# Projections as seven block products in a stage of their own, spilled to HBM, before the attention

## The chip, the cores and the metric

One core of one Trainium2 chip runs the kernel. The metric is device time in microseconds of a whole execution; three runs of the kernel before took 895.08, 895.60 and 896.56 us. One core has five instruction queues that run side by side and meet only through semaphores: TensorE (PE, matmuls and transposes; its weight loads are shown apart as PEld), VectorE (DVE), ScalarE (ACT), GpSimd (POOL) and SyncE (SP, which here issues all DMAs).

## What is computed

A gated cross-attention block with a mixture-of-experts FFN over 8 sequences of 128 tokens and 512 features, all FP32. The part that the change touches:

```
x = rmsnorm(layernorm(x), ln_weight)                  # 8 x 128 x 512
q = x @ w_q.T ; k = ctx @ w_k.T ; v = ctx @ w_v.T     # each (1024 x 512) @ (512 x 4096), 32 heads of 128
score = softmax(where(mask, q k^T + position_bias, -inf))
attn  = score @ v                                     # per sequence and head, 128 x 128 x 128
x = x + tanh(g0) * (hidden + attn @ w_out.T)          # (1024 x 4096) @ (4096 x 512)
x = x + tanh(g1) * ffn(layernorm(x))                  # base product 512 x 512, top 2 of 8 low-rank experts
```

## The kernel before, in words

Large products run as three matmuls in a reduced-precision FP32 type: each operand is a rounded part (`_hi`, made by ACT) and a remainder (`_lo`, made by GpSimd or DVE), and `product` issues hi*hi, hi*lo, lo*hi over chunks of 128 features (lines 910 to 912). Scores, attention and transposes are plain FP32 matmuls.

The program walks over heads. In step h TensorE projects k and q of head h+1 (`project_qk`, 48 matmuls of 512 columns), makes its scores (`make_scores`, L984) and attends with head h (`attend`, L1012); every fourth step projects v of the next four heads (`project_v`, 96 matmuls), every second step the output of two heads (`project_out`). ACT copies projections out of PSUM (L464, L488), rounds weights (L452) and takes the exponentials (L532). GpSimd makes the remainders of the weights (`make_lo`, L351), adds mask and position bias (L375) and scales the probabilities (L386). DVE adds the bias to the scores, takes the maxima and turns the probabilities in 32 x 32 blocks (`turn_probs`, L748), except in the first and last head, where TensorE does (L996). SP loads four weight pieces of 256 KB a step (L312 to L318) when the remainders of the step before are made, and the position bias (L325).

The order of every queue is written out by hand; a queue waits in order at each `wait_ge`.

## Time and profile before

| | |
|---|---|
| runs | 895.08, 895.60, 896.56 us, median 895.60 |
| span of the profiled execution | 895.4 us (its own time beside the span is not given) |
| mean granted TensorE clock | 0.996 of full speed |
| busy: PE, DVE, ACT, POOL | 98%, 63%, 40%, 39% |
| moved by DMA | 44.29 MB, 49 GB/s over the span |

The span runs from the first to the last instruction. Matmuls are pipelined: the duration of one (0.39 us) overlaps the next, so the distance between starts is the price of one in a stream. In the timeline each row is an instruction, or equal ones merged (xN), with start and duration in us; in brackets stands idle time before it and what ended it.

### The profile page before, as it was taken

How to read it: one execution, taken by the hardware profiler on the slowest of the kernel's cores; microseconds unless marked ns; L12 is line 12 of the kernel's file. 1: busy time of each engine (PE TensorE's matmuls, PEld its weight loads, DVE VectorE, ACT ScalarE, POOL GpSimd, SP SyncE). 2: the span in 40 equal slices, each digit the busy share in tenths (PEclk: the TensorE clock that was granted, in tenths of full speed). 3: DMA queues.
4: the chain of work that ended last, by engine and by line, in shares of the span. 5: the costliest groups of instructions: out<-in, count | busy, mean ns of one | idle time of the engine just before them, and what ended most of it. 6: DMA issues, size and time to landing. Idle time of an engine off the chain costs nothing.

```text
span 895.4 us, 13418 instructions
## 1 busy us (share of the span) xinstructions
PE 877.2 (98%) x4386; PEld 735.7 (82%) x4386; DVE 560.4 (63%) x1380; ACT 354.6 (40%) x987; POOL 345.3 (39%) x318
## 2 busy tenths in 40 slices
PE   8899999999999999999999999999999999999998
PEld 6787888878888788878888788888888788887886
DVE  6868683477627683386824775286843878259664
ACT  5545351525314352344415253152614353155342
POOL 1444460445215441244505361244502544063466
PEclk9999999999999999999999999999999999999999
DMA  8202110111102030111101111031201111001001
GB/s 304 98 27 75 51 51 4 48 54 50 51 1 75 24 97 3 47 50 50 53 0 50 50 50 50 0 97 29 70 3 47 50 50 53 0 25 49 1 36 60
DMA packets 27868, 44.29 MB, mean 49 GB/s; under 512 B 3264, under 2 KB 7488, under 8 KB 27840
## 3 DMA queue, kind: packets, MB, share of 16 engines
q1 hardware_dynamic: 27840, 43.94, 14.8%
q8 instruction: 15, 0.25, 0.1%
q14 instruction: 13, 0.11, 0.0%
HBM read 41.83 MB, written 2.10 MB: 49 GB/s over the span
## 4 chain that ended last, share of the span: by engine, by line
issue 49%; PE 19%; POOL 17%; DVE 10%; ACT 2%; DMA 1%; SPq 1%; POOLq 1%; DVEq 0%
PE proj L910 5%; DVE probsT L748 5%; PE proj L911 5%; PE proj L912 5%; POOL probs L386 3%; POOL full_bias L375 3%; POOL wv_lo L351 3%; POOL wq_lo L351 3%; POOL wk_lo L351 2%; ACT probs L532 2%; POOL wo_lo L351 1%; DMA acc<-in_x 1%; PE attended L1012 1%; DVE acc L683 1%; PE score L984 1%
## 5 line engine op out<-in xcount | busy, mean ns | idle before, releaser
L748 DVE STREAM_TRANSPOSE probsT<-probs 32x128 f32<-32x128 f32 (+1 forms) x736 | 252.6, 343 | 18.3 <-POOL probs L386 8.1
L762 DVE TENSOR_TENSOR acc<-proj,acc 128x512 f32<-128x512 f32 x120 | 82.3, 691 | 140.3 <-PE proj L912 140.3
L386 POOL TENSOR_TENSOR probs<-probs,prob_scale 128x512 f32<-128x512 f32 x64 | 66.7, 1042 | 259.8 <-DVE prob_scale L735 257.6
L351 POOL TENSOR_TENSOR wo_lo<-stage,wo_hi 128x512 fp32r<-128x512 f32 x30 | 38.9, 1298 | 238.3 <-ACT wo_hi L452 238.3
L488 ACT ACTIVATE kT<-proj 128x512 f32<-128x512 f32 x64 | 38.3, 599 | 207.1 <-PE proj L912 205.4
L721 DVE TENSOR_TENSOR probs<-score,full_bias 128x512 f32<-128x512 f32 x64 | 43.9, 686 | 114.5 <-PE score L984 114.0
L532 ACT ACTIVATE probs<-probs,neg_max 128x128 f32<-128x128 f32 x256 | 99.4, 390 | 33.3 <-DVE neg_max L727 31.9
L910 PE MATMUL proj<-wo_hi,attn_hi 128*128 128x512 f32 x240 | 97.6, 407 | 5.3 <-DVE acc L762 4.2
L910 PE MATMUL proj<-wv_hi,ctxT_hi 128*128 128x512 f32 x256 | 101.3, 396 | 1.5 <-DVE wv_lo L635 0.8
L910 PE MATMUL proj<-ctxT_hi,wk_hi 128*128 128x512 f32 x256 | 101.4, 396 | 0.0
L911 PE MATMUL proj<-wv_lo,ctxT_hi 128*128 128x512 f32 x256 | 100.0, 391 | 0.0
L912 PE MATMUL proj<-wv_hi,ctxT_lo 128*128 128x512 f32 x256 | 99.9, 390 | 0.0
L911 PE MATMUL proj<-ctxT_lo,wk_hi 128*128 128x512 f32 x256 | 99.8, 390 | 0.0
L912 PE MATMUL proj<-xT_hi,wq_lo 128*128 128x512 f32 x256 | 99.8, 390 | 0.0
L910 PE MATMUL proj<-xT_hi,wq_hi 128*128 128x512 f32 x256 | 99.7, 389 | 0.1
L912 PE MATMUL proj<-ctxT_hi,wk_lo 128*128 128x512 f32 x256 | 99.7, 389 | 0.0
L911 PE MATMUL proj<-xT_lo,wq_hi 128*128 128x512 f32 x256 | 99.6, 389 | 0.0
L912 PE MATMUL proj<-wo_hi,attn_lo 128*128 128x512 f32 x240 | 95.3, 397 | 0.0
L911 PE MATMUL proj<-wo_lo,attn_hi 128*128 128x512 f32 x240 | 95.3, 397 | 0.0
L488 ACT ACTIVATE qT<-proj 128x512 f32<-128x512 f32 x64 | 38.3, 599 | 103.8 <-PE proj L912 103.8
L375 POOL TENSOR_TENSOR full_bias<-mask_bias,pos_bias 128x1024 f32<-128x1024 f32 x32 | 76.7, 2398 | 0.0
L464 ACT ACTIVATE v<-proj 128x512 f32<-128x512 f32 x56 | 33.5, 598 | 96.7 <-PE proj L912 96.7
(158 smaller groups left out, 1557.4 us busy)
## 6 DMA issues: line engine op xcount, KB each, us to landing
stage<-in_w_v SPq DMA_DIRECT2D x32, 256.0 KB, 2.8
stage<-in_w_k SPq DMA_DIRECT2D x32, 256.0 KB, 3.5
stage<-in_w_q SPq DMA_DIRECT2D x32, 256.0 KB, 4.1
stage<-in_w_o SPq DMA_DIRECT2D x32, 256.0 KB, 2.6
v<-in_ctx SPq DMA_DIRECT2D x8, 256.0 KB, 7.1
acc<-in_x SPq DMA_DIRECT2D x2, 1024.0 KB, 9.4
pos_bias<-in_bias SPq DMA_DIRECT2D x32, 64.0 KB, 1.8
out_dram<-acc SPq DMA_DIRECT2D x8, 256.0 KB, 2.0
```

The costliest lines, as they stand in the source:

```text
L351: pool.tensor_tensor(lo, raw, hi.bitcast(F32), ALU.subtract).then_inc(lo_made, 1)
L375: pool.tensor_tensor(full_bias[:, :, :], mask_bias[:, :, :], pos_bias[:, p, :].unsqueeze(1).broadcast_to([P, B, P]), ALU.add).then_inc(bia ...
L386: pool.tensor_tensor(probs[:, a:b, :], probs[:, a:b, :], prob_scale[:, a:b].unsqueeze(2).broadcast_to([P, HALF, P]), ALU.mult).then_inc(pr ...
L464: act.activation(v[:, t, :], proj[t % 2][:, :], ACT.Copy).then_inc(v_copied, 1)
L488: act.activation((kT, qT)[k][:, half * BANK:(half + 1) * BANK], proj[half][:, :], ACT.Copy).then_inc(qk_copied, 1)
L532: ins = act.activation(probs[:, b, :], probs[:, b, :], ACT.Exp, bias=neg_max[:, b:b + 1], scale=1.0, accum_out=sums[:, b:b + 1])
L721: dve.tensor_tensor(probs[:, a:b, :], score[half][:, :].rearrange("p (b k) -> p b k", b=HALF), full_bias[:, a:b, :], ALU.add).then_inc(sco ...
L748: ins = dve.transpose(probsT[cols:cols + Q, a:b, rows:rows + Q], probs[rows:rows + Q, a:b, cols:cols + Q])
L762: dve.tensor_tensor(acc[:, t, :], proj[t % 2][:, :], acc[:, t, :], ALU.add).then_inc(out_added, 1)
L910: pe.matmul(to, lh, rh, start=(start and i == 0), stop=False)
L911: pe.matmul(to, lh, rl, start=False, stop=False)
L912: ins = pe.matmul(to, ll, rh, start=False, stop=(stop and i == n - 1))
```

## The change

A first stage makes all of v, k and q. Each is a product of a 1024 x 512 by a 512 x 4096 matrix; it is cut into four groups of 1024 columns (12 groups: v 0 to 3, k 4 to 7, q 8 to 11), and each group, as a product of 2 x 2 blocks, is made by seven block products instead of eight. The weight sums are made by GpSimd, four per group over 1024 columns (`sum_p5`, `sum_p7`, `sum_p6`, `sum_p3`), the token sums by DVE, once for ctx and once for x. The steps run in the order P1, P2, P6, P5, P7, P4, P3; each is four products ("places") of six matmuls of 512 columns. P1, P6, P7 and P4 add up in the PSUM banks `chain`, P2, P5 and P3 in `extra`; ACT keeps the sums on the way (`kept_p1`, `kept_u2`), ACT and DVE make the four result blocks c11, c22, c21, c12, and SP stores them to scratch tensors in HBM (`v_scr`, `k_scr`, `q_scr`, 16 MB each).

A second stage walks over the heads. SP loads k and q of a head (two buffers each), v (three buffers, a 128-column slice of a 512-column row) and the head's piece of the output weights. TensorE turns all probabilities, eight transposes a head set between the out matmuls, and ACT copies them out. The output product of a group of 2 or 4 heads ("turn", `TURNS`) is made during the next turn, spread over its heads. The FFN at the end keeps its order; `acc` is loaded from x again after the first stage, and GpSimd begins the sums in it.

The core of the diff:

```diff
-            def project_qk(h, j):
-
-                p = (j + 1) % 2
-                for k in range(2):
-                    pe.wait_ge(lo_made, split_k(h) + k)
...
-                        project_half(h, p, k, half)
...
-                project_qk(h + 1, j)
-                if is_first(h):
-                    turn_probs(h)
-                for half in range(2):
-                    make_scores(h + 1, half)
-                    attend(h, j, half)
...
+GROUPS = 12
+V_GROUPS = 4
+X_FIRST = 8
+STEPS = 7
+PLACES = 4
+PER_GROUP = STEPS * PLACES
...
+TURNS = (2, 2, 4, 4, 4, 4, 4, 4, 2, 2)
...
+        k_scr = nc.dram_tensor("k_scr", (H, P, T), F32).ap()
+        q_scr = nc.dram_tensor("q_scr", (H, P, T), F32).ap()
+        v_scr = nc.dram_tensor("v_scr", (H // 4, P, B, 4 * P), F32).ap()
...
+        w_from = [w_raw[A11], w_raw[A12], w_raw[A11], w_sum, w_raw[A21], w_raw[A22], w_raw[A12]]
+        t_from = [t_raw[B11], t_raw[B21], t_sum[1], t_sum[0], t_raw[B12], t_raw[B21], t_raw[B22]]
...
+            def load_kq(h):
+                p = h % 2
+                if h >= 2:
+                    sp.wait_ge(scores_made, 2 * (h - 2) + 2)
+                sp.dma_start(kT[p][:, :], k_scr[h, :, :]).then_inc(kq_loaded[p], 16)
+                sp.dma_start(qT[p][:, :], q_scr[h, :, :]).then_inc(kq_loaded[p], 16)
...
+            def load_v(h):
+                if h >= 3:
+                    sp.wait_ge(attn_made, 2 * (h - 3) + 2)
+                at = slice((h % 4) * P, (h % 4 + 1) * P)
+                sp.dma_start(v[h % 3][:, :, :], v_scr[h // 4, :, :, at]).then_inc(v_loaded[h % 3], 16)
...
+            def load_bias(h):
+                p = h % 2
+                if h >= 2:
+                    sp.wait_ge(bias_made, h - 1)
+                sp.dma_start(pos_bias[p][:, :], bias[h, :, :]).then_inc(bias_loaded[p], 16)
...
+            def load_piece(n):
+                p = n % 2
+                kind, i = split[n]
+                if n >= 2:
+                    sp.wait_ge(piece_lo_made, n - 1)
+                src = w_o[i, :, :] if kind == "head" else w_base[i, :, :] if i < C else w_b
+                sp.dma_start(wo_raw[:, p, :], src).then_inc(piece_loaded[p], 16)
...
+                if g == GROUPS - 1:
+                    for i in range(STEPS):
+                        sp.wait_ge(w_lo_made[i], GROUPS)
+                        sp.wait_ge(t_lo_made[i], 1 if i == S_P1 else 2)
+                    wait_stored(X_FIRST)
+                    for h in range(2):
+                        load_kq(h)
+                        load_bias(h)
+                        load_v(h)
+                        load_piece(h)
+                    load_v(2)
+                    sp.dma_start(b_base_sb[:, :], b_base.partition_broadcast(P)).then_inc(base_bias_loaded, 16)
...
+            sp.dma_start(acc[:, :, :], x.rearrange("b p d -> p b d")).then_inc(acc_loaded, 16)
+            wait_stored(GROUPS - 1)
+            sp.dma_start(ag[:, :, :], w_ag.rearrange("p (c n) -> p c n", c=C)).then_inc(ag_loaded, 16)
+            next_piece = 2
+            for h in range(H):
+                if h + 2 < H:
+                    load_kq(h + 2)
+                    load_bias(h + 2)
+                while next_piece < len(split) and next_piece <= pieces_at(h)[-1] + 2:
+                    load_piece(next_piece)
+                    next_piece += 1
+                if h + 3 < H:
+                    load_v(h + 3)
...
+            def sum_p5(g):
+                pool.wait_ge(w_loaded[A21], 16 * (g + 1))
+                pool.wait_ge(w_loaded[A22], 16 * (g + 1))
+                if g > 0:
+                    pool.wait_ge(w_lo_made[S_P5], g)
+                pool.tensor_tensor(w_sum[:, :], w_raw[A21][:, :], w_raw[A22][:, :], ALU.add).then_inc(w_summed[0], 1)
...
+            def sum_p6(g):
+                pool.wait_ge(w_lo_made[S_P1], g + 1)
+                pool.wait_ge(w_summed[1], g + 1)
+                pool.tensor_tensor(w_raw[A11][:, :], w_raw[A11][:, :], w_sum[:, :], ALU.add).then_inc(w_summed[2], 1)
...
+            for g in range(GROUPS):
+                make_lo(g, S_P4)
+                if g == 3:
+                    pool.wait_ge(ln_chain, 1)
+                    pool.tensor_tensor(rstd[:, :], var_eps[:, :], half_neg[:, :], ALU.pow).then_inc(ln_pow, 1)
...
+                if g + 1 < GROUPS:
+                    sum_p5(g + 1)
+                    sum_p7(g + 1)
+                    make_lo(g + 1, S_P1)
+                    sum_p6(g + 1)
+                    make_lo(g + 1, S_P2)
+                    sum_p3(g + 1)
...
+            def make_c21(g, t):
+                i = t % ACT_RING
+                act.wait_ge(products, prod(g, S_P4, t))
+                uses = (PLACES * g + t) // ACT_RING
+                if uses > 0:
+                    act.wait_ge(act_stored[i], 16 * uses)
+                act.activation(act_out[i][:, :], chain[t][:, :], ACT.Copy, scale=-1.0).then_inc(c21_made, 1)
...
+            def make_c11(g, t):
+                dve.wait_ge(products, prod(g, S_P2, t))
+                dve.wait_ge(p1_kept, placed(g, t))
+                to = out_place(g, t)
+                dve.tensor_tensor(to, extra[t][:, :], kept_p1[t][:, :], ALU.add).then_inc(c11_made, 1)
...
+            def product(g, i, t, to, start):
+                for c in range(2):
+                    if g == 0 and i == S_P1 and t == 0:
+                        pe.wait_ge(first_w_lo, c + 1)
+                        pe.wait_ge(first_t_lo, c + 1)
+                    ins = three(to, *operands(g, i, t, c), start=start and c == 0, stop=c == 1)
+                ins.then_inc(products, 1)
...
+            for g in range(GROUPS):
+                forms_made(g, S_P1)
+                for t in range(PLACES):
+                    if g > 0:
+                        pe.wait_ge(c21_made, placed(g - 1, t))
+                    product(g, S_P1, t, chain[t][:, :], True)
...
+                forms_made(g, S_P6)
+                for t in range(PLACES):
+                    pe.wait_ge(p1_kept, placed(g, t))
+                    product(g, S_P6, t, chain[t][:, :], False)
...
+                forms_made(g, S_P5)
+                for t in range(PLACES):
+                    pe.wait_ge(c11_made, placed(g, t))
+                    product(g, S_P5, t, extra[t][:, :], True)
...
+                forms_made(g, S_P4)
+                for t in range(PLACES):
+                    pe.wait_ge(u3_kept, placed(g, t))
+                    product(g, S_P4, t, chain[t][:, :], False)
+                forms_made(g, S_P3)
+                for t in range(PLACES):
+                    pe.wait_ge(c22_made, placed(g, t))
+                    product(g, S_P3, t, extra[t][:, :], False)
...
+            def make_scores(h, half):
+                p = h % 2
+                pe.wait_ge(kq_loaded[p], 32 * (h // 2 + 1))
+                if h == 0:
+                    pe.wait_ge(c21_made, placed(GROUPS - 1, half))
+                else:
+                    pe.wait_ge(scores_biased, 2 * (h - 1) + half + 1)
...
+            for h in range(2):
+                make_scores(h, 0)
+                make_scores(h, 1)
+            for b in range(B):
+                turn_one(0, b)
+            for h in range(H):
+                before, after = tiles_at(h)
+                if h + 2 < H:
+                    make_scores(h + 2, 0)
+                for n, t in before:
+                    put_out_next(n, t)
+                attend(h, 0)
+                if h + 2 < H:
+                    make_scores(h + 2, 1)
+                todo = [(h + 1, b) for b in range(B)] if h + 1 < H else []
+                for n, t in after:
+                    todo = put_out_next(n, t, todo)
+                for head, b in todo:
+                    turn_one(head, b)
+                attend(h, 1)
```

SP's queue, one head of the loop before: the four pieces of a step, then the bias.

```order
L312 DMA stage<-in_w_o 128x512 [waits lo_made]
L315 DMA stage<-in_w_v 128x512
L317 DMA stage<-in_w_k 128x512
L318 DMA stage<-in_w_q 128x512
L325 DMA pos_bias<-in_bias 128x128 [waits bias_made]
```

SP's queue, two heads of the loop after: keys, queries and bias of a head, a piece of output weights, v of the head after it.

```order
L318 DMA kT0<-k_scr 128x1024 [waits scores_made]
L319 DMA qT0<-q_scr 128x1024
L331 DMA pos_bias0<-in_bias 128x128 [waits bias_made]
L339 DMA wo_raw<-in_w_o 128x512 [waits piece_lo_made]
L325 DMA v1<-v_scr 128x8x128 [waits attn_made]
L318 DMA kT1<-k_scr 128x1024 [waits scores_made]
L319 DMA qT1<-q_scr 128x1024
```

No load of keys and queries stood in the loop before; after, each pair stands behind a load of v that waits for `attn_made`.

TensorE's queue before, one head: scores and attention between the projections of k and q and the output.

```order
L984 MATMUL score0<-kT,qT 128x128 [waits scores_biased]
L984 MATMUL score0<-kT,qT 128x128 x3
L1012 MATMUL attended0<-probsT,v 128x128 [waits attn_lo_made,probs_turned]
L1012 MATMUL attended0<-probsT,v 128x128 x3
L984 MATMUL score1<-kT,qT 128x128 [waits scores_biased]
L984 MATMUL score1<-kT,qT 128x128 x3
L1012 MATMUL attended1<-probsT,v 128x128 [waits attn_lo_made,probs_turned]
L1012 MATMUL attended1<-probsT,v 128x128 x3
L910 MATMUL proj0<-wo_hi,attn_hi 128x512 [waits qk_copied,lo_made]
```

TensorE's queue after, from the end of one head's turn into the next (chain0 and chain1 are the score banks, chain2 and chain3 the attention's, extra0 an out bank):

```order
L1218 MATMUL chain3<-probsT0,v2 128x128 [waits attn_lo_made,v_loaded2,probsT_copied]
L1218 MATMUL chain3<-probsT0,v2 128x128 x3
L1193 MATMUL chain0<-kT1,qT1 128x128 [waits scores_biased,kq_loaded1]
L1193 MATMUL chain0<-kT1,qT1 128x128 x3
L1232 MATMUL extra0<-wo_hi1_0,attn_hi1_0 128x512 [waits piece_lo_made,attn_lo_made,out_added]
L1235 MATMUL extra0<-wo_lo1_0,attn_hi1_0 128x512
```

The scores of the head two further on follow the attention directly, and wait for `kq_loaded`.

GpSimd's queue after, in the first stage: what it makes between two groups (w_lo5, w_lo0 and w_lo1 are remainders, the others weight sums).

```order
L462 TENSOR_TENSOR w_lo5<-w_raw3,w_hi5 128x1024 [waits w_hi_made5]
L433 TENSOR_TENSOR w_sum<-w_raw2,w_raw3 128x1024 [waits w_lo_made3,w_loaded3,w_loaded2]
L443 TENSOR_TENSOR w_raw2<-w_raw0,w_raw2 128x1024 [waits w_summed_p5,w_loaded0]
L462 TENSOR_TENSOR w_lo0<-w_raw0,w_hi0 128x1024 [waits w_hi_made0]
L450 TENSOR_TENSOR w_raw0<-w_raw0,w_sum 128x1024 [waits w_summed_p7,w_lo_made0]
L462 TENSOR_TENSOR w_lo1<-w_raw1,w_hi1 128x1024 [waits w_hi_made1]
L456 TENSOR_TENSOR w_raw1<-w_raw1,w_raw0 128x1024 [waits w_summed_p6,w_lo_made1]
```

And before, for one head:

```order
L351 TENSOR_TENSOR wo_lo<-stage,wo_hi 128x512 [waits hi_made]
L351 TENSOR_TENSOR wv_lo<-stage,wv_hi 128x512 [waits hi_made]
L351 TENSOR_TENSOR wk_lo<-stage,wk_hi 128x512 [waits hi_made]
L351 TENSOR_TENSOR wq_lo<-stage,wq_hi 128x512 [waits hi_made]
L386 TENSOR_TENSOR probs<-probs,prob_scale 128x512 [waits scale_made]
L386 TENSOR_TENSOR probs<-probs,prob_scale 128x512 [waits scale_made]
```

The weight remainders of the projections move into the first stage, as seven 1024-column operations a group with the four sums.

## Rows read from the trace of the kernel before

**Rows 1.** The page: busy time by engine, and its costliest group.

```profile
PE 877.2 (98%) x4386; PEld 735.7 (82%) x4386; DVE 560.4 (63%) x1380; ACT 354.6 (40%) x987; POOL 345.3 (39%) x318
...
L748 DVE STREAM_TRANSPOSE probsT<-probs 32x128 f32<-32x128 f32 (+1 forms) x736 | 252.6, 343 | 18.3 <-POOL probs L386 8.1
```

**Rows 2.** Waits: who waited for whom, total us, times, longest us.

```profile
POOL probs L386 <- DVE prob_scale L735: 257.6, 41, 15.3
...
PEld proj L910 <- DVE acc L762: 7.2, 7, 1.4
```

**Rows 3.** Timeline of PE, matmuls of 512 columns in a stream.

```profile
29.10 0.39 PE L910 MATMUL proj<-wv_hi,ctxT_hi 128*128 128x512 f32 x1
...
33.88 0.39 PE L910 MATMUL proj<-wv_hi,ctxT_hi 128*128 128x512 f32 x1
```

**Rows 4.** Timeline of PE, transposes, scores and attention of 128 columns.

```profile
62.03 1.04 PE L996 MATMUL turned<-ident,probs 128*128 128x128 f32 x8
62.90 1.06 PE L984 MATMUL score<-kT,qT 128*128 128x128 f32 x8
63.79 1.06 PE L1012 MATMUL attended<-probsT,v 128*128 128x128 f32 x8
```

**Rows 5.** Groups by line and shape: count, busy us, mean ns, idle before.

```profile
L910 PE MATMUL proj<-ctxT_hi,wk_hi 128*128 128x512 f32 x256 | 101.4, 396 | 0.0
...
L375 POOL TENSOR_TENSOR full_bias<-mask_bias,pos_bias 128x1024 f32<-128x1024 f32 x32 | 76.7, 2398 | 0.0
...
L386 POOL TENSOR_TENSOR probs<-probs,prob_scale 128x512 f32<-128x512 f32 x64 | 66.7, 1042 | 259.8 <-DVE prob_scale L735 257.6
...
L351 POOL TENSOR_TENSOR wk_lo<-stage,wk_hi 128x512 fp32r<-128x512 f32 x34 | 44.3, 1302 | 3.9 <-ACT wk_hi L452 3.7
...
L452 ACT ACTIVATE wk_hi<-stage 128x512 fp32r<-128x512 f32 x34 | 21.2, 624 | 0.0
```

**Rows 6.** Timeline of PE, the first projecting matmul.

```profile
5.75 0.50 PE L910 MATMUL proj<-wv_hi,ctxT_hi 128*128 128x512 f32 x1 [0.20 <-DVE ctxT_lo L640]
```

**Rows 7.** DMA issues: count, KB each, median us from issue to landing.

```profile
stage<-in_w_q SPq DMA_DIRECT2D x32, 256.0 KB, 4.1
...
pos_bias<-in_bias SPq DMA_DIRECT2D x32, 64.0 KB, 1.8
```

**Rows 8.** Windows: busy time by engine, granted clock, DMA share, GB/s.

```profile
391.00:398.00 7.00, 6.51 (x42) 5.22 (x40) 6.52 (x15) 4.25 (x18) 0.56 (x1) 1.00 0.43 150
```

**Rows 9.** Waits of SP's own queue.

```profile
SPq L312 <- POOL wq_lo L351: 405.1, 31, 33.8
```

**Rows 10.** Timeline of SP, and of POOL around its releasing instruction.

```profile
391.59 0.33 SPq L312 DMA_DIRECT2D stage<-in_w_o  x1
...
393.02 0.38 SPq L318 DMA_DIRECT2D stage<-in_w_q  x1
...
414.80 1.30 POOL L351 TENSOR_TENSOR wq_lo<-stage,wq_hi 128x512 fp32r<-128x512 f32 x1
...
416.27 0.33 SPq L312 DMA_DIRECT2D stage<-in_w_o  x1
```

**Rows 11.** Windows of PE: busy time, granted clock, DMA share, GB/s.

```profile
26.00:27.00 1.00, 1.00 (x6) 0.50 0.00 0
...
29.00:30.00 1.00, 1.00 (x5) 1.00 0.00 0
...
407.00:407.50 0.50, 0.50 (x4) 1.00 0.40 116
```

**Rows 12.** Timeline of PE around its longest standstill.

```profile
21.88 0.39 PE L912 MATMUL proj<-wv_hi,ctxT_lo 128*128 128x512 f32 x1
24.95 1.46 PE L929 MATMUL turned<-ident,full_bias 128*128 128x128 f32 x8 [2.68 <-DVE full_bias L669]
...
27.77 0.78 PE L910 MATMUL proj<-wv_hi,ctxT_hi 128*128 128x512 f32 x1
```

**Rows 13.** Timeline of PE, the first matmul of the end.

```profile
837.71 0.48 PE L910 MATMUL proj<-wo_hi,attn_hi 128*128 128x512 f32 x1
```

More of the change, by code:

```diff
@@ L56 @@
 MASKED = -1e30
[L57 removed]
+BANK = 512
 WARM_UP = 9
[L59 to L82 removed]
@@ new lines, in pieces_at, with attn_place, tiles_at @@
+        def pieces_at(h):
+            n = piece_of_head[h]
+            return [n, n + 1] if n + 1 < len(split) and split[n + 1][0] == "last" else [n]
+        def attn_place(h):
+            p, j = TURN_OF[h] % 2, h - FIRST_OF[TURN_OF[h]]
+            return attn_hi[p][j], attn_lo[p][j]
+        def tiles_at(h):
+            n = TURN_OF[h]
+            if n == 0:
+                return [], []
+            each = B // TURNS[n]
+            a = (h - FIRST_OF[n]) * each
+            tiles = [(n - 1, t) for t in range(a, a + each)]
+            return tiles[:each // 2], tiles[each // 2:]
```

1311 lines of the change are left out of this document (716 added, 595 removed).

## Prediction, made before the changed kernel was run

> **What bounds the kernel now.** I read the page's busy line first: TensorE is busy 877.2 of 895.4 us and no other engine reaches 64% [rows 1]. Then the waits: TensorE's largest for another engine sums to 7.2 us (its weight loads, for DVE's adds), while GpSimd alone waits 257.6 us for one of its operands [rows 2]. So TensorE's instruction stream is the time, and its price list is short. A 512-column matmul starts 0.2276 us after the last one: 21 steps between the two rows shown, 4.78 us [rows 3]. A 128-column pass (scores, attention, transposes alike) starts about 0.11 us after the last: eight transposes 0.87 us, eight score passes 0.89 us [rows 4]. The four score matmuls of a half show as eight passes there, so scores and attention take 16 passes each a head, the eight transposes of a head 8.
>
> The execution's span is 895.4 us and the median of the runs 895.6, so the sum is made in span and needs no correction.
>
> **What the change takes from TensorE and gives it.** The projections take 2304 matmuls now (nine groups of 256, one shown [rows 5]) and 12 x 7 x 24 = 2016 after: 288 x 0.2276 = 65.5 us less. The transposes of the probabilities move from DVE to TensorE: 240 more, 240 x 0.109 = 26 us. DVE loses 252.6 us of transposes [rows 1], worth nothing by itself, since TensorE hardly waits for them. On matmuls alone that is 895.4 - 65.5 + 26 = 856 us. The rest is waits, so I lay the new program out in four stretches.
>
> **First stage: 475 us.** 2016 x 0.2276 = 458.8, and 32 transposes of x 3.5. Real matmuls start at about 5.8 us, as now [rows 6]: the first operands are 256 KB each in both. Group 0 has no group before it to hide its operands. Its third step needs a weight sum that GpSimd reaches after two half remainders, one 1024-column remainder and three 1024-column sums. GpSimd's prices are 1.30 us for a 512-column remainder (2.6 for 1024) and 2.40 us for a 1024-column add [rows 5]: from about 10.6 us (estimate: the second step's weights have landed behind 1.5 MB of loads, and ACT has rounded the first operands and these), 2.6 + 3 x 2.4 give 20.4, ACT's rounding (0.62 per 512 columns [rows 5]) and DVE's remainder 23. TensorE has finished its two steps of 5.5 us by 18.8. With smaller waits of this kind I take 7 us. In later groups the same chain (17 us of GpSimd, 17 of ACT) runs most of a group, 38 us, ahead, and an eviction (0.6 us on ACT) has at least three products of 1.37 us before its bank is needed. I see no wait there and cost those edits at nothing; if that cover went, each us would count twelve times. Bounds: 465 (no wait in group 0) and 500 (2 us in each group, a transfer's latency [rows 7], where ACT's two output buffers are short).
>
> **Between the stages: 20 us.** The loads for heads 0 to 2 (4.4 MB) are issued some 9 us before the first stage's last matmul, once the last c22 is stored. Behind them on the same queue stand the last stores (2 MB), x again (2 MB), the gate matrix and keys and queries of head 2 (1.3 MB). 9.7 MB at the rate of busy queues (1.05 MB in 0.43 x 7.0 us, 348 GB/s [rows 8]) are 28 us, less 9, plus 1.6 us of latency: 20. Only then can the scores of head 2 run, which stand first in the head loop. Bounds: 13 (head 0's softmax chain alone) and 26.
>
> **Head loop, the deciding stretch: 579 us.** TensorE's own work is 1240 passes x 0.11 = 137 us and 720 matmuls x 0.2276 = 164 us, 301 in all. The wait is new. In each turn SP issues v of head h+3 only after both halves of head h have attended, because v has three buffers. SP's queue waits in order: it spent 405.1 us before L312 for GpSimd [rows 9]. Behind v stand keys and queries of head h+3, whose own condition was met a head earlier. And the scores of head h+3 are TensorE's next instruction after the attention that released v. Nothing is left on TensorE to cover the transfer; the turn's out tiles, transposes and attention all stand behind the waiting score.
>
> The price of one wait: 0.17 us from the releasing engine's end to the issue (GpSimd ends at 416.10, SP issues at 416.27 [rows 10]); then v, k and q, 512 KB each. The nearest rows are the four 256 KB loads that SP issues together: the last is issued 1.43 us after the first [rows 10] and lands 4.1 us later [rows 7], 5.5 us for 1 MB. Of these 3.0 us are transfer (0.43 x 7.0 [rows 8]); the 64 KB bias load, which moves in 0.2 us, lands in 1.8 [rows 7], so 1.6 are latency. v is cut into rows of 512 B, as that bias load is: 64 KB kept the queues busy 0.40 x 0.5 = 0.20 us [rows 11], so 512 KB take 1.6 to 1.8. Latency 1.6, v 1.8, k and q 3.0 make 6.4; with the burst's gaps between transfers ((5.5 - 1.6) / 3.0 = 1.3) 7.8. I take 7.0, near the middle, and with both semaphores 7.3 us a turn. Bounds 6.7 and 8.1.
>
> After such a wait the clock falls. In the trace TensorE stood still from 22.3 to 24.95 us [rows 12]; the granted clock then read 0.50 (1.2 GHz), and 1.00 (2.4 GHz) again from 29 us on [rows 11]. 16 transposes and 3 matmuls took from 24.95 to 29.10 us [rows 3, 12], 4.15 us instead of 16 x 0.109 + 3 x 0.228 = 2.43: 1.7 us lost. The Trainium skill ("TensorE: Matmul & The Clock Gate", section "HAM oscillation — how this bites in real kernels") says that a loop whose matmuls wait for a DMA in each turn starts each turn at the low clock. By that rule every one of the 29 waits pays the row's 1.7 us, 49 us; were the fall an affair of the start alone, the sum would be 58 us below mine. The standstill is longer here than in the trace, so the fall comes before the work and not into it: I take 2.0 us. Bounds: 0, and a burst wholly at 1.2 GHz, 24 x 0.455 + 40 x 0.176 - 10.0 = 8.0 us (twice the matmul's step; 16 transposes from 24.95 to 27.77 [rows 12]).
>
> This happens in the turns 1 to 29: 29 x (7.3 + 2.0) = 270 us. Two light turns at the start, without out tiles, go by GpSimd's chain instead (bias add 2.40, two scalings of 1.04 [rows 5]), and GpSimd's start of the sums (eight passes over 512 columns) delays one turn: 8 us more. Within a turn of some 19 us ACT's, DVE's and GpSimd's 6 us each lie hidden. 301 + 270 + 8 = 579.
>
> The Trainium skill ("DMA: Bandwidth & Descriptors", section "Anatomy of one DMA — SWDGE (gpsimd) path") fits a DMA of another issue path as 2.0 us + bytes / 436e3. For 1.57 MB that is an estimate of 5.6 us, and the total would be about 1090; but for this kernel's 1.05 MB it gives 4.4 where the rows show 5.5, and the rows decide.
>
> **End: 57 us**, as now: the last out tiles and the FFN keep their chain, which starts at 837.71 of 895.4 us [rows 13].
>
> **Sum.** 475 + 20 + 579 + 57 = 1131 us, 26% slower. Without the 270 us it would be 861, near the 856 of the first count.
>
> **Rivals.**
> Loads in time (faster): if keys and queries of head h+3 are in place when the attention of head h ends, TensorE runs on and the time is 1131 - 270 = 861 us, 4% faster. It decides from the point where the transfer is issued 7 us before the end of a turn. For it: their own condition is met a head earlier. Against it: the order on SP's queue and its long in-order waits [rows 9]. 9%.
> The clock stays low: each burst runs at 1.2 GHz to its end, 8.0 instead of 2.0 us, 1131 + 29 x 6.0 = 1305 us. For it: in the trace the level came back only after 4 us of work. Against it: it did come back, during work of the same kind [rows 11], and a burst here has 10 us. 6%.
> The first stage waits for stores: 2 us in each group, 24 us, 1155. For it: the c21 stores stand behind a 512 KB load on SP's queue, and ACT has two buffers for them. Against it: their bank is not needed for another 5 us. 10%, inside the range.
>
> **Numbers.** Forecast, the waits in series at about my prices: 75%. Its range comes from the bounds: the wait at 6.7 and the clock at 0.3 give 1131 - 29 x 2.3 = 1064, a quicker change of stages 10 to 20 less, so 1045; the wait at 8.1 and the clock at 4 give 1131 + 29 x 2.8 = 1212, some us more elsewhere, so 1225. With the store rival inside, 1045 to 1225 leaves out the faster rival, the low clock and thin tails, about 2 in 10. About 0.2% is what a measurement can tell from no change. Faster is the first rival, 9%; within 0.2% needs a chance meeting of terms, 1%; slower 90%.
>
> **What would show it.** Right: in the head loop TensorE's idle time stands before the score matmuls with the load of k or q as releaser, some 29 times 7 us; SP waits for the attention; turns repeat every 19 to 20 us; the granted clock dips in each; the first stage runs 38.3 us a group with TensorE full. Wrong: turns of 10 us with the loads landed before the scores (then SP's order does not bind), or a first stage well beyond 475 us.

## The result, and the profile after

The changed kernel takes 1182.28 us (median of 4 runs, 1179.87 to 1185.98) beside 895.81 us of the kernel before on the same chip: a ratio of 1.319, 95% interval 1.316 to 1.322. The prediction was 1131 us, with 1045 to 1225 as its range. The profiled execution took 1180.75 us with a span of 1179.0; the four stretches of the prediction are read in that span.

The page of the changed kernel first: busy time by engine, the granted clock in 40 slices, and the costliest group. They answer to [rows 1].

```profile
PE 910.9 (77%) x4338; PEld 764.9 (65%) x4338; DVE 455.5 (39%) x778; ACT 425.3 (36%) x1043; POOL 458.3 (39%) x317
...
PEclk8899999999999999966777677787787778787999
...
L1193 PE MATMUL chain<-kT,qT 128*128 128x128 f32 x512 | 99.3, 357 | 225.7 <-DMA qT<-q_scr 225.7
```

TensorE, 98% busy before, is at 77%, and from slice 18 (which begins at 501 us) to slice 37 its clock is at six to eight tenths on average. The costliest group is no longer a long instruction but the idle time in front of a short one. The waits say the same, for TensorE and for SP's own queue; they answer to [rows 2, 9].

```profile
POOL full_bias L501 <- DMA pos_bias<-in_bias: 320.9, 30, 25.5
...
PE chain L1193 <- DMA qT<-q_scr: 225.7, 31, 10.5
```

```profile
SPq L339 <- POOL wo_lo L517: 457.2, 31, 21.8
...
SPq L325 <- PE chain L1218: 63.7, 27, 4.1
```

SP waits in two places of a turn: at L339 (a piece of w_o, which needs GpSimd's remainder) and behind it at L325 (v, which needs the attention). GpSimd's wait for a bias, in the first fence, looks like a large number of an engine off the path. The experiments come back to it.

One turn on TensorE's timeline, that in which head 4 attends: the scores of head 6, the last attention of the turn, and the scores of head 7, which open the next. The passes answer to [rows 3, 4].

```profile
600.82 2.08 PE L1193 MATMUL chain<-kT,qT 128*128 128x128 f32 x8 [6.97 <-DMA qT<-q_scr]
...
609.94 1.06 PE L1218 MATMUL chain<-probsT,v 128*128 128x128 f32 x8
618.77 2.08 PE L1193 MATMUL chain<-kT,qT 128*128 128x128 f32 x8 [7.78 <-DMA qT<-q_scr]
```

SP's timeline in the same turn answers to [rows 10]:

```profile
609.48 0.33 SPq L339 DMA_DIRECT2D wo_raw<-in_w_o  x1
611.02 0.53 SPq L325 DMA_DIRECT2D v<-v_scr  x1
611.60 0.66 SPq L318 DMA_DIRECT2D kT<-k_scr  x1
612.29 0.43 SPq L319 DMA_DIRECT2D qT<-q_scr  x1
612.77 0.43 SPq L331 DMA_DIRECT2D pos_bias<-in_bias  x1
```

The attention ends at 611.0 and v is issued at 611.02, keys, queries and the bias right behind it; the scores start when queries are there, 7.75 us later. In 27 of the 29 turns v is issued about 0.03 us after the attention. Eight score passes then take 2.08 us where they took 1.06 [rows 4]. The fine windows of that turn say why (columns: TensorE's busy time, granted clock, DMA share, GB/s); they answer to [rows 8, 11].

```profile
600.50:601.00 0.50, 0.18 (x1) 0.50 0.00 0
...
606.50:607.00 0.50, 0.50 (x7) 0.95 0.00 0
...
612.50:613.00 0.50, 0.00 (x0) 1.00 0.53 160
...
614.00:614.50 0.50, 0.00 (x0) 0.50 1.45 373
```

The turn begins at 0.50 (1.2 GHz) and is at 0.95 and above from 606.5 on, 5.7 us after its first pass. While TensorE stands still the clock falls back to 0.50; from 614 to 617 us the queues move 344 to 385 GB/s.

For the sums, windows over the head loop and over the end (busy time of PE, PEld, DVE, ACT and POOL, then clock, DMA share, GB/s):

```profile
519.96:1120.57 600.61, 379.92 (x1961) 327.84 (x1961) 189.06 (x375) 184.87 (x642) 197.62 (x138) 0.78 0.29 95
...
1120.57:1179.00 58.43, 52.71 (x275) 42.60 (x273) 36.30 (x138) 18.73 (x41) 33.18 (x73) 1.00 0.10 37
```

And the first stage, by the rows in which TensorE waited (they answer to [rows 6, 12]); the last row is the first score:

```profile
6.45 0.47 PE L1106 MATMUL chain<-w_hi,t_hi 128*128 128x512 f32 x1 [0.58 <-DVE t_lo L795]
8.25 0.47 PE L1106 MATMUL chain<-w_hi,t_hi 128*128 128x512 f32 x1 [0.87 <-DVE t_lo L795]
29.60 0.79 PE L1106 MATMUL chain<-w_hi,t_hi 128*128 128x512 f32 x1 [10.88 <-DVE w_lo L800]
51.87 0.77 PE L1106 MATMUL chain<-w_hi,t_hi 128*128 128x512 f32 x1 [4.03 <-ACT kept_p L640]
70.01 0.50 PE L1106 MATMUL chain<-w_hi,t_hi 128*128 128x512 f32 x1 [1.85 <-ACT act_out L648]
...
344.30 0.50 PE L1106 MATMUL chain<-t_hi,w_hi 128*128 128x512 f32 x1 [2.21 <-ACT act_out L648]
...
494.08 1.95 PE L1193 MATMUL chain<-kT,qT 128*128 128x128 f32 x16
```

The stretches beside the prediction: first stage 494.1 us (475), between the stages 25.9 (20), head loop 600.6 (579), end 58.4 (57); together 1179.0 (1131). In the head loop TensorE is busy 379.9 us and idle 220.7. Of the idle time 29 waits before scores make 225.7 - 10.5 - 0.7 = 214.5 us (the two taken off lie ahead of the loop), 7.40 us each. Of the busy time 301 us were work at full clock in the prediction, and 79 us came on top, 2.7 us a turn. The expectations below count all of it as the price of the low clock, which is a little too much. Laid over the granted clock, 144 us of TensorE's busy time in the loop ran at 1.2 GHz; at full clock that work takes half as long, so the low clock costs 72 us, 2.5 us a turn. The other 7 us are TensorE's own work: 308 us at full clock, not 301. The loop of the last kernel below, reckoned in the same way, has 307.

### The profile page after: what moved, and what is told of

Same layout as the page of the kernel before. It is cut to its first block, busy times and chain, and to the rows that moved or that the text cites. A ratio compares the mean times of both kernels' runs of the same rounds, so it can differ in the third digit from the quotient of the medians.

```text
span 1179.0 us, 12542 instructions
## 1 busy us (share of the span) xinstructions
PE 910.9 (77%) x4338; PEld 764.9 (65%) x4338; DVE 455.5 (39%) x778; ACT 425.3 (36%) x1043; POOL 458.3 (39%) x317
## 4 chain that ended last, share of the span: by engine, by line
PE 64%; DMA 18%; POOL 6%; SPq 4%; DVE 4%; issue 3%; ACT 1%; DVEq 0%; POOLq 0%; ACTq 0%
DMA qT<-q_scr 14%; PE chain L1193 7%; PE chain L1106 6%; PE chain L1108 6%; PE chain L1107 6%; PE extra L1232 6%; PE extra L1235 6%; PE extra L1238 6%; PE extra L1106 5%; PE extra L1108 5%; PE extra L1107 5%; PE chain L1218 5%; PE extra L1205 2%; SPq L318 2%; SPq L325 1%
## 5 line engine op out<-in xcount | busy, mean ns | idle before, releaser
L1193 PE MATMUL chain<-kT,qT 128*128 128x128 f32 x512 | 99.3, 357 | 225.7 <-DMA qT<-q_scr 225.7
L1193 PEld LDWEIGHTS chain<-kT,qT 128*128 128x128 f32 x512 | 87.9, 259 | 232.0 <-DMA qT<-q_scr 232.0
L501 POOL TENSOR_TENSOR full_bias<-mask_bias,pos_bias 128x1024 f32<-128x1024 f32 x32 | 75.5, 2359 | 324.7 <-DMA pos_bias<-in_bias 320.9
L462 POOL TENSOR_TENSOR w_lo<-w_raw,w_hi 128x1024 fp32r<-128x1024 f32 x35 | 85.9, 2455 | 161.7 <-ACT w_hi L602 161.7
L1232 PE MATMUL extra<-wo_hi,attn_hi 128*128 128x512 f32 x240 | 120.9, 504 | 0.0
L1235 PE MATMUL extra<-wo_lo,attn_hi 128*128 128x512 f32 x240 | 115.3, 480 | 0.0
L1238 PE MATMUL extra<-wo_hi,attn_lo 128*128 128x512 f32 x240 | 113.2, 472 | 0.0
L1106 PE MATMUL chain<-t_hi,w_hi 128*128 128x512 f32 x256 | 100.1, 391 | 2.2 <-ACT act_out L648 2.2
L1107 PE MATMUL chain<-t_lo,w_hi 128*128 128x512 f32 x256 | 99.7, 389 | 0.0
L1108 PE MATMUL chain<-t_hi,w_lo 128*128 128x512 f32 x256 | 99.6, 389 | 0.0
L1106 PE MATMUL extra<-t_hi,w_hi 128*128 128x512 f32 x192 | 74.7, 389 | 0.0
```

The lines of the kernel that those rows point to most:

```text
L462: pool.tensor_tensor(w_lo[i][:, :], w_from[i][:, :], w_hi[i][:, :].bitcast(F32), ALU.subtract).then_inc(w_lo_made[i], 1)
L501: pool.tensor_tensor(full_bias[:, :, :], mask_bias[:, :, :], pos_bias[p][:, :].unsqueeze(1).broadcast_to([P, B, P]), ALU.add).then_inc(bia ...
L1106: pe.matmul(to, lh, rh, start=start, stop=False, skip_group_check=True)
L1107: pe.matmul(to, lh, rl, start=False, stop=False, skip_group_check=True)
L1108: return pe.matmul(to, ll, rh, start=False, stop=stop, skip_group_check=True)
L1193: ins = pe.matmul(score[half][:, (b % HALF) * P:(b % HALF + 1) * P], qT[p][:, at], kT[p][:, at], start=True, stop=True)
```

## The experiments

Each ran beside the kernel before on the same chip; the medians of that kernel were 896.2 to 896.5 us. Line numbers move by a few lines from kernel to kernel. The table has each profiled run by the stretches above (ends of the first stage, of the transition, of the loop and of the span, from TensorE's timeline), so that an edit's effect can be seen where it was made. The profiled executions lie within 0.5% of the medians; e1_kq_ahead's, at 1128.6 us, is the furthest off.

| kernel | median us | first stage | to first score of the loop | head loop | end |
|---|---|---|---|---|---|
| changed kernel | 1182.3 | 494.1 | 25.9 | 600.6 | 58.4 |
| e1_kq_ahead | 1123.3 | 490.8 | 25.9 | 551.8 | 58.3 |
| e2_kq_first | 1112.5 | 492.7 | 26.3 | 532.1 | 58.4 |
| e3_busy_wait | 1130.6 | 492.7 | 25.1 | 555.0 | 58.4 |
| e4_kq2_early | 1114.6 | 491.9 | 16.5 | 545.5 | 58.4 |
| e5_all_ahead | 931.3 | 491.5 | 16.7 | 363.7 | 58.4 |
| e6_bias_ahead | 1184.2 | 493.8 | 25.6 | 606.7 | 58.4 |
| e7_sums_apart | 932.1 | 493.4 | 16.6 | 362.1 | 58.3 |
| e8_ring4 | 923.0 | 488.7 | 13.1 | 360.2 | 58.4 |
| e9_loop | 889.8 | 488.3 | 12.7 | 327.6 | 58.3 |
| e10_group0 | 884.6 | 482.1 | 14.0 | 327.1 | 58.4 |

**Keys and queries ahead of v.** (e1_kq_ahead) In SP's loop:

```
+            load_kq(2)
             for h in range(H):
+                if h + 3 < H:
+                    load_kq(h + 3)
                 if h + 2 < H:
-                    load_kq(h + 2)
                     load_bias(h + 2)
...
                 if h + 3 < H:
                     load_v(h + 3)
```

> SP issues keys and queries of head h+3 ahead of v of head h+3, so that they no longer stand behind the wait for the attention of head h. Theory (the 29 waits are made by SP's order alone, and the low clock by the waits): TensorE's idle time before the score matmuls (225.7 us in the changed kernel) falls under 20 us, the granted clock in the head loop (mean 0.78) rises over 0.95, turns take 10 us instead of 17 to 20, and the time falls by 29 x 7.4 + 79 = 294 us to about 888 us. Rival 1 (another wait takes the place: the bias or GpSimd's and DVE's softmax chain, 6 us of work on each engine but in series): turns of 13 to 15 us, 950 to 1040 us. Rival 2 (the clock falls for another reason than the wait): the idle goes, the mean clock stays at 0.78, about 967 us.

Measured: 1123.3 us, ratio 1.252 [1.250, 1.255]. The theory fell, 59 us instead of 294. The waits before the scores did go, and a wait of the same length stood in another place, before the transposes:

```profile
PE extra L1207 <- POOL probs L512: 164.7, 29, 13.9
```

The timelines of SP, GpSimd and TensorE show one round of it:

```profile
623.91 0.33 SPq L339 DMA_DIRECT2D wo_raw<-in_w_o  x1
625.24 0.53 SPq L325 DMA_DIRECT2D v<-v_scr  x1
...
626.99 0.43 SPq L331 DMA_DIRECT2D pos_bias<-in_bias  x1
```

```profile
633.36 2.34 POOL L503 TENSOR_TENSOR full_bias<-mask_bias,pos_bias 128x1024 f32<-128x1024 f32 x1 [9.47 <-DMA pos_bias<-in_bias]
635.65 2.04 POOL L512 TENSOR_TENSOR probs<-probs,prob_scale 128x512 f32<-128x512 f32 x2
639.96 1.27 POOL L519 TENSOR_TENSOR wo_lo<-wo_raw,wo_hi 128x512 fp32r<-128x512 f32 x1 [2.26 <-ACT wo_hi L717]
```

```profile
636.75 0.48 PE L1207 MATMUL extra<-ident,probs 128*128 128x128 f32 x1 [7.24 <-POOL probs L512]
```

The bias stands last on SP's queue behind a wait for the piece and a wait for the attention. It lands 6.4 us after its issue (behind v, keys and queries), GpSimd adds it in 2.3 us, and only then scales the probabilities that the transposes need, because GpSimd works in order too. Its remainder of the piece comes last, after ACT's rounding, which stands behind the exponentials of the scores with that bias, and releases SP for the next round: 623.91 to 641.25 us, 17.3 us. So a turn of the changed kernel has two closed rounds of waits side by side: attention, v, keys and queries, scores; and piece, v, bias, GpSimd's sum, maximum and exponentials, rounding, remainder, piece, with the transposes hanging on it. They share v's wait, and their lengths are close: 17.3 us for the second one here, 17 to 20 us for most turns of the changed kernel. Of the three outcomes on record rival 1 comes nearest in kind, but its turns (13 to 15 us) were too short.

**The same wait, v last behind it.** (e2_kq_first) SP waits for the attention as before, then issues keys and queries, the bias, and v.

```
+                if h > 0 and h + 2 < H:
+                    sp.wait_ge(attn_made, 2 * (h - 1) + 2)
                 if h + 2 < H:
                     load_kq(h + 2)
                     load_bias(h + 2)
+                if h > 0 and h + 2 < H:
+                    load_v(h + 2)
...
-                if h + 3 < H:
-                    load_v(h + 3)
```

> The wait for the attention of the turn before stays on SP, but keys and queries are issued first behind it and v, which the next turn does not need, after them. Theory (the wait is issue, latency and the transfer of all that stands ahead in the queues): each wait loses v's issue (0.6 us) and its transfer (1.5 to 1.8 us), so 7.4 becomes 5.3 to 5.9 us, the clock's loss of 2.7 us a turn stays, and the time is 1182 - 29 x 1.8 = 1130 us (1120 to 1140). Rival (the wait is latency of k and q alone, v beside them costs nothing): 7.4 us and 1182 us.

Measured: 1112.5 us (two runs), below the expected 1120 to 1140. A row of waits and one of TensorE's timeline:

```profile
PE chain L1195 <- DMA qT<-q_scr: 165.7, 31, 10.1
```

```profile
622.91 2.08 PE L1195 MATMUL chain<-kT,qT 128*128 128x128 f32 x8 [5.10 <-DMA qT<-q_scr]
```

Without the 10.1 and 0.6 us ahead of the loop, 29 waits make 155.0 us, 5.3 each: v's place in the queue was worth 2.1 us a wait, 60 us in all. The loop is 8.5 us shorter than those 60 explain. Most of that is the clock: TensorE is busy 369 us in this loop instead of 380, because 121 us of its work, not 144, ran at 1.2 GHz. The bias moves ahead of v with keys and queries, so the second round may get shorter at the same time; whether that is why this edit did more than the one before was not tested.

**TensorE kept busy through the wait.** (e3_busy_wait) In make_scores, ahead of the wait for keys and queries:

```
+                if h >= 3 and half == 0:
+                    for _ in range(32):
+                        pe.matmul(score[0][:, 0:P], ident[:, :], ident[:, :], start=True, stop=True)
                 pe.wait_ge(kq_loaded[p], 32 * (h // 2 + 1))
```

> Nothing of the loads changes; ahead of each waiting score TensorE multiplies the unit matrix by itself 32 times (64 passes of 128 columns, 7.0 us at 0.11 us each) into the bank that the score then overwrites: extra work that changes no result. Theory (the clock falls because TensorE stands still): idle before the scores falls from 7.4 to about 0.5 us a turn, the turn keeps the same wait from the release of v to the scores, but the granted clock stays at 1.00 in the whole turn, and the time falls by the clock's price alone, 79 us, to about 1103 us. Rival (the low clock is not made by the standstill): the clock stays at 0.5 for the first 6 us of each turn, the 64 passes take up to 14 us, and the time is 1180 to 1350 us.

Measured: 1130.6 us (two runs) instead of 1103. The clock did what was expected. The window over the head loop, and one turn on TensorE and on SP:

```profile
519.00:1070.00 551.00, 525.03 (x3796) 482.94 (x3796) 183.91 (x372) 179.06 (x642) 194.92 (x136) 0.98 0.32 104
```

```profile
652.95 1.06 PE L1221 MATMUL chain<-probsT,v 128*128 128x128 f32 x8
653.85 7.31 PE L1192 MATMUL chain<-ident 128*128 128x128 f32 x64
663.34 1.16 PE L1196 MATMUL chain<-kT,qT 128*128 128x128 f32 x8 [2.18 <-DMA qT<-q_scr]
```

```profile
654.63 0.33 SPq L339 DMA_DIRECT2D wo_raw<-in_w_o  x1
655.01 0.53 SPq L325 DMA_DIRECT2D v<-v_scr  x1
```

The mean clock of the loop goes from 0.78 to 0.98 without any change of the loads: the standstill makes the low clock, and rival 2 of the first run falls with it. But only 45.6 of the 79 us came back in the loop. The bursts, each from a waiting score to the end of that turn's attention, sum to 306.6 us instead of 363.8, which is 57.2 less. The ways from the attention to the next waiting scores sum to 11.5 us more. In the turn shown the attention ends at 654.0 and v is issued at 655.01, because SP waits until 654.63 for GpSimd's piece: the burst grew shorter, and there the second round sets the turn. That happened in three turns more than in the changed kernel, and costs 2.9 us; in 24 of the 29 turns v still follows the attention after about 0.03 us. The other 8.7 us lie between the issue of v and the scores; their cause was not traced.

**Keys and queries of head 2 ahead of the last stores.** (e4_kq2_early) Beside the edit of the first run, ahead of the c12 stores and of the load of x:

```
+                if g == GROUPS - 1:
+                    load_kq(2)
                 for t in range(PLACES):
                     sp.wait_ge(c12_made, placed(g, t))
...
+            load_bias(2)
             sp.dma_start(acc[:, :, :], x.rearrange("b p d -> p b d")).then_inc(acc_loaded, 16)
```

> As the first of these runs, and besides keys and queries of head 2 are issued ahead of the last c12 stores and its bias ahead of the 2 MB of x. Theory (between the stages the scores of head 2 wait for transfers that stand ahead in the queues): the 10.5 us idle before the first score of the head loop fall to 0 to 3 us, unless the softmax chain of head 0 sets the start (transposes at 506.8 in the changed kernel, 12.7 us after the first stage), and the time is 6 to 10 us below the first of these runs. Rival (the transition waits for the softmax chain and the stores anyway): within 3 us of the first of these runs.

Measured: 1114.6 us, ratio 1.244 [1.242, 1.246], 8.8 us below the first run, as expected. The transition shrinks from 25.9 to 16.5 us; behind it GpSimd's start of the sums (16.5 us) stands in the way of the transposes of head 2, a wait of 15.4 us.

**Only the bias ahead.** (e6_bias_ahead) Keys and queries stay behind v; the old calls in the loop remain for head 2 alone:

```
             for h in range(H):
+                if h + 3 < H:
+                    load_bias(h + 3)
...
                 if h + 3 < H:
                     load_v(h + 3)
+                    load_kq(h + 3)
```

> The other half alone: the bias is issued a head earlier and ahead of v; keys and queries stay behind v and its wait, as in the changed kernel. Theory of two loops side by side: the wait before the scores stays, 7.4 us 29 times, nothing else in a turn is late, and the time stays at 1182 us within 15. Rival (the chain through the bias is the one that sets the turn, and keys and queries only show its end): the time falls as far as with keys and queries moved, to about 1123 us or below.

Measured: 1184.2 us (two runs), no change, as the theory of two rounds has it. GpSimd's waits for a bias are gone, and TensorE's are what they were:

```profile
PE chain L1196 <- DMA qT<-q_scr: 229.0, 31, 10.3
...
POOL full_bias L504 <- DMA pos_bias<-in_bias: 37.4, 2, 25.8
```

**Both ahead.** (e5_all_ahead) In turn h, beside the edits of the run with head 2 early; these calls replace the loop's older ones:

```
+            load_bias(3)
+            load_kq(3)
             for h in range(H):
+                if h > 0 and h + 3 < H:
+                    load_bias(h + 3)
+                    load_kq(h + 3)
...
                 if h + 3 < H:
                     load_v(h + 3)
```

> The bias of head h+3 and then keys and queries of head h+3 are issued in turn h ahead of the piece of w_o and of v, a turn earlier than in the run with keys and queries of head 2 early, from which the rest is taken. New theory (two loops of waits lie side by side in a turn: v - keys and queries - scores, and piece of w_o - v - bias - GpSimd's bias sum - its scaling - transposes; with one cut, the other still sets 17 us turns): with both cut TensorE's waits for GpSimd's scaled probabilities (164 us in the run before) fall under 25 us, turns take TensorE's own 7 to 13 us, the mean clock in the head loop is over 0.95 and the time is 492 (first stage) + 16 + 301 + 20 (light turns and the 16.5 us in which GpSimd starts the sums) + 58 = 887 us (875 to 905). Rival 1 (the softmax chain itself, scores to bias sum to maximum to exponentials to scaling to transposes, is too long for a turn): turns of 13 us or more, over 980 us. Rival 2 (the clock stays low without long waits): about 930 us.

Measured: 931.3 us, ratio 1.039 [1.038, 1.041]. One half alone gives 0 us (bias), the other 59 us (keys and queries), and both (with 9 us of the transition) 251 us. The expected 887 us is missed by 44: TensorE's waits for the scaled probabilities are 34.9 us where under 25 were expected, 14.4 of them behind GpSimd's sums, and turns take 10.8 us.

**What is left in the loop.** (e7_sums_apart, e8_ring4) The first of two runs parts GpSimd's sums; the second adds two buffers to that, and counts their stores by 16 instead of 32 a group.

```
-                if h == 0:
-                    begin_sums()
+                if h < 2:
+                    begin_sums(h)
```

```
-ACT_RING = 2
+ACT_RING = 4
```

> As the run with all loads ahead; besides GpSimd starts the sums of four tiles after turn 0 and of four after turn 1, instead of all eight (16.5 us) after turn 0. Theory: the transposes of head 2, which waited 15.4 us behind it in the run with keys and queries of head 2 early, wait some 8 us less there, and the next turn takes at most a part back: 4 to 8 us below the run with all loads ahead. Rival: the wait only moves to the next turn, no difference above 2 us.

> As the run before it in this list, with four output buffers instead of two for the c21 blocks that ACT evicts. Theory (TensorE's waits for these evictions, 1.85 us in group 2 and 2.21 us in group 9 of the changed kernel, are stores that still read the two buffers): both waits go, 4 us less, and the last c21 blocks are issued in 3 instead of 7 us, up to 4 us more: 4 to 8 us less. Rival (the transfers behind the stores are the limit, not the buffers): within 2 us.

Measured: 932.1 us, so the rival holds for the sums (TensorE waits 5.5 us behind the first four tiles and 8.1 behind the next, read in the second run); and 923.0 us with four buffers, 9.1 less: 4.7 us in the first stage, where TensorE's two waits for act_out are gone (runs without an edit there spread from 490.8 to 494.1 us), and 3.5 in the transition. The steady turn still waits once, shown on TensorE's and on DVE's timeline of the run with four buffers:

```profile
680.34 0.33 PE L1214 MATMUL extra<-ident,probs 128*128 128x128 f32 x1 [0.58 <-POOL probs L517]
```

```profile
678.19 0.69 DVE L995 TENSOR_TENSOR attn_lo<-chain,attn_hi 128x512 fp32r<-128x512 f32 x1 [2.56 <-ACT attn_hi L735]
678.80 0.17 DVE L986 RECIPROCAL sums_inv<-sums 128x4 f32<-128x4 f32 x1
```

DVE makes the next head's scales only after a remainder for which it waits 2.56 us. So two last kernels (e9_loop, e10_group0) move work without taking any away. In the first, among DVE's instructions (begin_sums now by dve.tensor_scalar instead of GpSimd's):

```
             for h in range(H):
-                if h + 1 < H:
-                    prob_scales(h + 1)
...
+                if h + 2 < H:
+                    prob_scales(h + 2)
                 attn_rest(h, 1)
+                if h in (0, 1):
+                    begin_sums(h)
```

In the second, among ACT's instructions of group 0 and, with the third and fourth sum alike, among DVE's:

```
-                next_hi(g, S_P2)
+                if g > 0:
+                    next_hi(g, S_P2)
                 for t in range(PLACES):
                     keep_u3(g, t)
+                if g == 0:
+                    next_hi(g, S_P2)
...
                     make_w_lo(0, S_P5)
+                    sum_third_token(0)
...
                     make_w_lo(0, S_P7)
+                    sum_last_token(0)
```

> As the run with four c21 buffers, with three moves: DVE starts the sums instead of GpSimd (8 x 0.7 us beside work instead of 2 x 8.3 us in GpSimd's row), the scales of the probabilities of a head are made by DVE ahead of its last remainder of the turn instead of behind it, and the bias, keys and queries of head 3 are issued ahead of the 2 MB of x. Theory (what is left above 887 us are GpSimd's sums in the way of the softmax of heads 2 and 3, 5.5 and 8.1 us of TensorE's waits, and 0.3 to 0.6 us in each of some 24 turns of 10.8 us, in which the transposes wait for GpSimd's scaling, which waits for DVE's scales behind a remainder): 13 + 10 us less, the turn 10.2 us, and the time is 900 us (895 to 908). Rival (GpSimd's bias sum sets the turn and the waits only change their place): within 8 us of the run with four buffers, 915 us or more.

> As the run with the three moves, and in group 0 DVE makes the third and fourth sum of the context only after the remainders of the third step, and ACT rounds the next group's second weight after its evictions. Theory (TensorE's 9.2 us before the third step are DVE's four sums of 3.2 us ahead of a remainder, its 4.1 us before the sixth step are ACT waiting for a load): 5 us and 4 us less, and 1 to 2 us of low clock behind them: 890 us (885 to 895), just under the kernel before. Rival (the sums that are moved back are late for the fifth and sixth step): no difference above 3 us.

Measured: 889.8 us, ratio 0.994 [0.992, 0.995], and 884.6 us, ratio 0.988 [0.986, 0.990]. Both lie below what was expected, the first by 5 us beyond its range: its loop falls from 360.2 to 327.6 us, ten more than the 23 reckoned for waits. A steady turn is now TensorE's own work and nothing else; the page, and the scores of two turns, from the last kernel:

```profile
PE 842.8 (96%) x4338; PEld 710.3 (81%) x4338; DVE 493.2 (56%) x786; ACT 423.6 (48%) x1043; POOL 443.0 (50%) x309
```

```profile
661.22 1.06 PE L1211 MATMUL chain<-kT,qT 128*128 128x128 f32 x8
...
671.24 1.06 PE L1211 MATMUL chain<-kT,qT 128*128 128x128 f32 x8
```

From one turn to the next these are 10.02 us. The seven products, the spill and the transposes on TensorE, with these orders of issue, make a kernel 1.2% faster than the one before.

## Why the prediction was right, and where it was not

Right, with sizes. The mechanism was named in its place: SP's order puts keys and queries behind a wait for the attention just before the scores that need them. 29 waits of 7.3 us were said and 29 of 7.40 came, SP issuing v 0.02 us after the attention in the turn shown. Of the parts of that price one was tested alone: v's place in the burst was reckoned at 1.8 us and was worth 2.1. The end took 58.4 us for 57 (its own row gives 57.7); the light turns cost 6.1 us of idle for 8; the steady groups run with TensorE full and two waits of 2 us, so the edits costed at nothing there were nearly that. The fit of the Trainium skill's page "DMA: Bandwidth & Descriptors" (section "Anatomy of one DMA — SWDGE (gpsimd) path"), made for one DMA of another issue path, gave an estimate of 5.6 us for the three loads; the trace does not agree, 7.75 us from v's issue to the scores in the turn shown, and the rows' way to the wait was the nearer one.

Four terms were too small, and make up 46 of the 48 us: the clock 14, TensorE's own work 7, the first stage 19, the change of stages 6.

The clock: 2.0 us a turn was taken, 58 us in all, and 72 came. In the turn shown 5.7 us of the burst ran at 1.2 GHz, which costs half of that, 2.9 us; over the 29 bursts it was 2.9 to 9.2 us, 4.8 on average. The row used for it [rows 12] was read a little wrong: in windows of half a microsecond the clock there is still 1.00 up to 25.5 us, 0.57 up to 26 and back at 1.00 from 29, so about 3.4 of the 4.15 us ran low. The pass price of 0.176 us taken from that row mixes both levels; here eight passes at 1.2 GHz took 1.72 us from start to start (600.82 to 602.54), 0.215 each, so the bound of 8.0 us was too low as well. By the rule of the Trainium skill's page "TensorE: Matmul & The Clock Gate" (section "HAM oscillation — how this bites in real kernels") every waiting turn starts at the low clock, and the trace agrees: the granted clock is 0.50 at the start of each of the 29 waiting scores. The rival in which the clock stays low to the end of every burst did not come.

TensorE's own work: 301 us was the sum of two prices, 0.11 us a pass and 0.2276 us a matmul of 512 columns; 308 came. For a turn with all 24 matmuls these prices give 9.86 us, and the last kernel's turns with TensorE full take 10.02. Which instruction takes the rest was not traced.

The first stage: 494.1 for 475. Group 0 was given 7 us of waits. Its third step started at 29.6 us instead of 23, because of what stands ahead of its last remainder on DVE and had not been counted: four sums of the context (the second and the fourth are shown). That the first two steps end at 18.8 us does not follow from the prediction's own prices (5.8 and two times 5.5 make 16.8); that the trace has 18.7 is luck. From DVE's and GpSimd's timelines of the changed kernel:

```profile
16.31 3.24 DVE L826 TENSOR_TENSOR t_sum<-t_raw,t_sum 128x1024 f32<-128x1024 f32 x1
...
22.95 3.18 DVE L836 TENSOR_TENSOR t_raw<-t_sum,t_raw 128x1024 f32<-128x1024 f32 x1
...
28.33 1.21 DVE L800 TENSOR_TENSOR w_lo<-w_raw,w_hi 128x1024 fp32r<-128x1024 f32 x1
```

```profile
15.30 3.17 POOL L443 TENSOR_TENSOR w_raw<-w_raw 128x1024 f32<-128x1024 f32 x1 [0.17 <-POOL w_sum L433]
...
51.46 2.38 POOL L443 TENSOR_TENSOR w_raw<-w_raw 128x1024 f32<-128x1024 f32 x1
```

With the wait at 51.87 and the two for stores the idle time is 19.8 us after the first real matmul, and the rest of the stage, 494.1 - 6.5 - 458.8 - 3.5 - 19.8 = 5.5 us, is where the clock was low behind those waits. Moving two of the sums and one rounding (the last kernel) took 6.2 us out of the stage.

Between the stages: 25.9 for 20, inside its bounds of 13 to 26. The run with head 2 early shows it was the place in SP's queue: 9.4 us.

Wrong was a step that the time did not show. "Without the 270 us it would be 861" and the rival "loads in time" took the wait before the scores as the only thing that holds a turn, with GpSimd's 6 us of work hidden. Moving keys and queries alone gave 1123 us. The bias stood behind the same wait on the same queue, and GpSimd, DVE and TensorE's transposes behind it. The edit that was costed by one round had two: with the bias alone ahead the loop stayed (606.7 us), with keys and queries alone it lost 49 us, with both 237. The profile after had the hint: 320.9 us of GpSimd's waiting for a bias, more than TensorE's 225.7 for queries. That the second round, 17.3 us, is no longer than the turn that the first one made is luck as far as the sum goes; nothing in the prediction had weighed it.

## What to carry to other kernels

List for each queue that waits in order what stands behind every wait, to the last small load, and follow each of these to the engine that needs it: a 64 KB bias at the end of the queue held a turn nearly as long as 1 MB of keys and queries. When a wait is removed and most of its time stays, look for a second round through the same wait before doubting the first; test the halves apart and together. A load that has its buffer free a turn ahead should be issued a turn ahead of any wait that it doesn't need.

## What the runs showed of the hardware that was not expected

DVE and GpSimd slow each other. A DVE sum of 1024 columns with both inputs in SBUF took 3.2 us beside GpSimd's sums, and DVE's remainder of the same size 1.21 us when GpSimd was idle; GpSimd's own sum took 3.17 us then and 2.38 when DVE ran nothing with both inputs in SBUF (rows above). It is not the kind of operation: one of the moved sums of the last kernel, the third, which took 3.26 us in the changed kernel, runs there while GpSimd is idle.

```profile
28.75 1.21 DVE L836 TENSOR_TENSOR t_raw<-t_raw 128x1024 f32<-128x1024 f32 x1
```

The Trainium skill's page "SBUF — State Buffer" (section "SBUF: two separate sides") says that such a DVE instruction and one of GpSimd take a shared pair of ports in turn, each for a whole instruction, and the trace agrees, most plainly in the rows below, where DVE's scale ends with GpSimd's instruction. The slowing also limits what the last kernel could win in group 0: the two remainders moved forward there took 3.4 us each beside GpSimd's sums, and the third step came 2.2 us sooner instead of 5.

It holds for the smallest instructions as well. DVE's scale of 128x4 takes 0.16 us, and 1.01 us in the turns of the kernel with four buffers where GpSimd's scaling starts beside it. Here GpSimd's scaling starts at 679.24 us, 0.04 us ahead of the second row, and takes about 1.1 us:

```profile
679.00 0.16 DVE L988 TENSOR_TENSOR prob_scale<-sums_inv,row_scale 128x4 f32<-128x4 f32 x1
...
679.28 1.01 DVE L988 TENSOR_TENSOR prob_scale<-sums_inv,row_scale 128x4 f32<-128x4 f32 x1
```

The load order within one burst has a price of its own: v ahead of keys and queries cost 2.1 us a turn, while its row of landing times (4.3 us at the median, as one of three loads) tells nothing of that.
